# Preparing each chunk under the products of the chunk before it, in an attention kernel with unfold and fold

**Profile.** The page is one execution under the profiler, slowest core; times in us unless marked ns, Lnnn a source line. Parts: engine busy times, 40 slices in busy tenths (PEclk is TensorE's granted clock), DMA queues, the critical chain, the costliest instruction groups (busy, mean ns, idle before and its releaser), DMA issues.

```text
span 1644.9 us, 55727 instructions; the slowest of 8 cores (1633.0 to 1644.9 us)
## 1 busy us (share of the span) xinstructions
PE 1447.4 (88%) x23466; PEld 596.2 (36%) x23466; DVE 1271.6 (77%) x2567; ACT 1138.0 (69%) x2037; POOL 334.2 (20%) x380
## 2 busy tenths in 40 slices
PE   3799899999979999999989699989989999997498
PEld 1523333333323443333333233433333333332166
DVE  4689888689758888788888588888888897783243
ACT  2247777678758778788887577787788787786110
POOL 3411210103034203201221303222122050510000
PEclk9868999799989999999999799999999999998699
DMA  3221111133213113121132322132111143124210
GB/s 112 87 64 33 43 57 33 49 106 93 85 49 117 56 53 94 54 60 36 50 93 63 98 67 80 53 90 88 34 52 58 51 118 93 31 81 102 59 51 6
DMA packets 89212, 110.95 MB, mean 67 GB/s; under 512 B 35810, under 2 KB 61018, under 8 KB 88833
## 3 DMA queue, kind: packets, MB, share of 16 engines
q1 hardware_dynamic: 87233, 106.99, 22.3%
q10 hardware_dynamic: 1728, 0.39, 0.1%
HBM read 80.77 MB, written 25.97 MB: 65 GB/s over the span
## 4 chain that ended last, share of the span: by engine, by line
PE 51%; DVE 23%; issue 9%; ACT 8%; DMA 5%; SPq 3%; POOL 1%; ACTq 0%; DVEq 0%; POOLq 0%
DVE mxs L1612 15%; PE wsum L1072 13%; PE score L1061 12%; PE aux L987 6%; ACT Pt L1313 5%; PE aux L1015 5%; PE aux L1038 4%; PE score L1228 3%; PE two L1050 2%; DMA t_pad<-tnew 1%; ACT Vall L1304 1%; PE aux L959 1%; SPq L487 1%; DVE qn L1598 1%; DVE nw L1571 1%
## 5 line engine op out<-in xcount | busy, mean ns | idle before, releaser
L1612 DVE TENSOR_REDUCE mxs<-two 128x1 f32<-128x512 f32 x1536 | 998.3, 681 | 211.7 <-PE two L1050 208.5
L1313 ACT ACTIVATE Pt<-score,escale 128x512 f32<-128x512 f32 x1536 | 960.1, 690 | 270.4 <-PE score L1061 265.7
L1050 PE MATMUL two<-K,Q 54*32 54x512 f16 x6144 | 531.5, 397 | 41.5 <-DVE mxs L1612 39.2
L1061 PE MATMUL score<-Q,K 56*32 56x512 f16 x6144 | 504.6, 392 | 49.1 <-ACT Pt L1313 47.5
L1072 PE MATMUL wsum<-Pt,Vh 128*32 128x256 f32 x6144 | 503.9, 400 | 24.9 <-issue 21.1
L1061 PEld LDWEIGHTS score<-Q,K 56*32 56x32 f16 x6144 | 122.0, 89 | 345.4 <-ACT Pt L1313 190.8
L1072 PEld LDWEIGHTS wsum<-Pt,Vh 128*32 128x32 f32 x6144 | 123.6, 109 | 293.8 <-issue 234.8
L1855 POOL COPY Vh<-Vall 128x144 f32<-128x144 f32 x96 | 29.6, 309 | 816.3 <-PE wsum L1072 760.4
L1050 PEld LDWEIGHTS two<-K,Q 54*32 54x32 f16 x6144 | 128.5, 89 | 118.6 <-DVE mxs L1612 115.0
L987 PE MATMUL aux<-x_split,w_split 128*128 128x512 f32 (+1 forms) x308 | 108.3, 448 | 2.5 <-ACT rstd L1285 2.5
L1873 POOL TENSOR_TENSOR OPc<-OPc,Rb 120x396 f32<-120x396 f32 (+2 forms) x66 | 66.4, 1044 | 142.3 <-DMA tq<-t_pad 142.3
(11 more groups left out here) (194 smaller groups left out, 970.7 us busy)
## 6 DMA issues: line engine op xcount, KB each, us to landing
qkp<-parts SPq DMA_DIRECT2D x48, 256.0 KB, 2.2
o_pad<-On SPq DMA_DIRECT2D x384, 20.6 KB
blocks<-t_pad SPq DMA_DIRECT2D x112, 65.8 KB, 2.3
blocks<-t_pad SPq DMA_DIRECT2D x56, 131.5 KB, 2.7
Q<-qkp SPq DMA_DIRECT2D x96, 72.0 KB
K<-qkp SPq DMA_DIRECT2D x96, 72.0 KB
Rb<-rden_pad SPq DMA_DIRECT2D x36, 185.6 KB
blocks<-t_pad SPq DMA_DIRECT2D x28, 197.2 KB, 2.8
```

The lines of the kernel that those rows point to most:

```text
L1050: last = mm(ring_bank(at)[32 * j:32 * j + 32, :], Q6[rows, b, i * P + 32 * j:i * P + 32 * j + 32], K6[rows, b, half * BANK:(half + 1) * BA ...
L1061: last = mm(score_bank(at)[32 * j:32 * j + 32, :], K6[rows, b, i * P + 32 * j:i * P + 32 * j + 32], Q6[rows, b, half * BANK:(half + 1) * B ...
L1313: act.activation(Pt[:, i % 4, half * BANK:(half + 1) * BANK], score_bank(2 * (KT * n + i) + half)[:, :], ACT.Exp, scale=escale[:, n // (SP ...
L1612: dve.tensor_reduce(mxs[:, n % 2, half, i:i + 1], ring_bank(ring(n, e)), AX_X, ALU.max).then_inc(max_done, 1)
```

**Old kernel.**

| | before |
|---|---|
| time, median of 3 runs | 1648.55 us (1644.25 to 1711.72) |
| profiled execution, its own time | 1646.71 us |
| its span, slowest core | 1644.9 us |
| busy TensorE / VectorE / ScalarE / GpSimd | 88% / 77% / 69% / 20% |
| row maxima, VectorE L1612 | 1536 x 681 ns |
| exponentials, ScalarE L1313 | 1536 x 690 ns |
| query and key products, TensorE L987 | 308 x 448 ns |
| value products, TensorE L1015 | 630 x 283 ns |
| matmuls of 1/std's spread, TensorE L959, in the loop | 672 x 273 ns (median) |
| chain of waits, by engine | TensorE 51%, VectorE 23%, issue 9%, ScalarE 8%, DMA 5%, SyncE's queue 3% |

**Reference program.**

```python
C, H, W, K, HEADS, SF = 32, 64, 64, 3, 8, 4
D = C * K * K            # 288 rows of the unfolded image
E = D // 2               # 144
DH = E // HEADS          # 18
N = H * W                # 4096 tokens, in SF = 4 spans of 1024

def layernorm_cols(cols, g, b):
    mu = mean(cols over D); var = var(cols over D)
    return (cols - mu) / sqrt(var + 1e-05) * g + b

def emha(x, wr, br, wqkv, we, be):
    t = (wr @ x + br).T
    q, k, v = split(t @ wqkv.T, 3)           # heads and spans apart
    attn = softmax(q @ k.T * SCALE)          # [1024, 1024] per head and span
    return we @ (attn @ v) + be

t = group_norm(x)
for layer in range(3):
    cols = unfold(t)                          # [288, 4096]
    cols = emha(layernorm_cols(cols, ln_g, ln_b), ...) + cols
    t = fold(cols)                            # sum of the nine shifted taps
y = x + elu(conv3x3(t)) ...
```

**Modification.** Chunk `g` now has two tables of slots. `READ[g]` starts its reading part (squares, sums, high and low parts, `stats`, `inverse_std`), and `FORM[g]` its forming part (`spread_rstd`, products, scaling, stores). `READ[g]` is `FORM[g - 1]`, except for the first chunk in the loop and the first of each layer, which start 12 slots ahead of their own `FORM`. A tile's seven products are issued in two blocks of 3 and 4. Folds take two buffers of inputs in turn, the old image rows are loaded apart from them, and fold, load, weight and bias slots move. A head's values have three buffers in place of two. The diff, cut to its core:

```diff
-THIRDS = ((0, 1), (2, 3), (4, 5, 6))
+HALVES = ((0, 1, 2), (3, 4, 5, 6))
...
-CHUNK_SLOT = (180, 207, 234, 266, 298, 330, 362, 394)
-BEGIN = {CHUNKS * u + c: LAYER_SLOTS * (u - 1) + CHUNK_SLOT[c]
-         for u in range(LAYERS) for c in range(CHUNKS) if CHUNKS * u + c >= LEAD}
-BEGIN.update({3: 6, 4: 42, 5: 69, 6: 109})
-CHUNK_SPAN = 32
+FORM_SLOT = (190, 212, 246, 270, 306, 335, 366, 387)
+FORM = {CHUNKS * u + c: LAYER_SLOTS * (u - 1) + FORM_SLOT[c]
+        for u in range(LAYERS) for c in range(CHUNKS) if CHUNKS * u + c >= LEAD}
+FORM.update({3: 18, 4: 50, 5: 84})
+FORM_SPAN = 20
+FIRST_READ = 12
+READ = {g: at - FIRST_READ if g == LEAD or g % CHUNKS == 0 else FORM[g - 1] for g, at in FORM.items()}
+READ_SPAN = 21
...
-STATS_AT = 4
-SPREAD_AT = 12
-QK_AT = (14, 15, 16, 18, 19, 20)
-REST_AT = 22
-V_AT = (28, 29, 25, 26)
-TAKE_AT = (30, 27)
-SCALE_AT = (17, 21, 24)
...
+SQUARE_AT, SUMS_AT, HIGH_AT, LOW_AT, STATS_AT = (2, 3, 4), 2, (7, 8, 12), 9, 10
+CHAIN_AT = tuple(2 * q + half for q, half in (
+    (11, 0), (12, 0), (12, 1), (13, 1), (15, 0), (15, 1), (16, 0), (17, 0), (18, 0), (18, 1), (19, 0), (19, 1), (20, 0)))
+FIRST_SQUARE_AT, FIRST_SUMS_AT, FIRST_HIGH_AT, FIRST_LOW_AT, FIRST_STATS_AT = (0, 1, 2), 0, (2, 3, 4), 3, 4
+FIRST_CHAIN_AT = tuple(range(10, 23))
+IMAGE_AHEAD, FIRST_IMAGE_AHEAD = 6, 7
+SPREAD_AT = 0
+QK_AT = (2, 3, 6, 7)
+REST_AT = 12
+V_AT = (18, 19, 15, 16)
+TAKE_AT = (19, 16)
+SCALE_AT = (5, 9, 14)
...
-FOLD_SLOT = (169, 186, 240, 304)
-LAST_THIRD = 229
-LOAD_SLOT = (142, 173, 206, 270)
-NORM_SLOT = (147, 175, 211, 275)
+FOLD_SLOT = (164, 170, 234, 291)
+LAST_FOLDS = (180, 190, 229)
+LOAD_SLOT = (142, 150, 206, 270)
+NORM_SLOT = (147, 155, 211, 275)
...
-WEIGHT_SLOTS = (37, 39, 41, 43, 100, 102, 104, 106)
+WEIGHT_SLOTS = (39, 41, 43, 45, 71, 73, 75, 77)
...
-        Vh = sb("Vh", [P, 2, KT, 32])
+        Vh = sb("Vh", [P, 3, KT, 32])
...
-        OPc = sb("OPc", [WIDE_K, 2, PLANE_ROWS, PAD])
-        Rb = sb("Rb", [NR + ODD, 2, PLANE_ROWS, PAD])
+        OPc = [sb(f"OPc{i}", [WIDE_K, 2, PLANE_ROWS - 1 + i, PAD]) for i in range(2)]
+        Rb = [sb(f"Rb{i}", [NR + ODD, 2, PLANE_ROWS - 1 + i, PAD]) for i in range(2)]
...
             def load_fold(p):
...
-                need(sp, fold_ready, p)
-                need(sp, cov_done, p)
+                need(sp, fold_ready, p - 1)
...
+            def load_old(p):
...
+                need(sp, cov_done, p)
...
                 sp.dma_start(tq[:, 0:4, :], t_pad[u, :, row + 1:row + 17, :]
-                             .rearrange("c (j y) x -> j c (y x)", j=4)).then_inc(post_in, 16)
+                             .rearrange("c (j y) x -> j c (y x)", j=4)).then_inc(tq_in, 16)
...
-                    if slot == begun(p) + (8 if p % SPLIT == 1 else 6):
+                    if slot == begun(p) - 5:
+                        load_old(p)
+                    if slot == begun(p) + 6:
                         store_new(p)
-                for g, at in BEGIN.items():
-                    if slot == at - 5:
+                for g in READ:
+                    if slot == image_load(g):
                         load_image(g)
...
             def stats(g, bank, folded=0):
...
-                else:
+                elif alone(g):
                     pe.wait_ge(vt_used, 2 * g)
                     need(pe, new_ready, folded)
...
+                else:
+                    pe.wait_ge(qn_ready, 3 * (g - 1) + 2)
...
             def spread_rstd(g, bank, folded=0):
...
+                if g >= LEAD:
+                    pe.wait_ge(vt_used, 2 * g)
...
             def qkv_rest(g):
...
+                if g >= LEAD and g + 1 < UNITS and not alone(g + 1):
+                    pe.wait_ge(pre_step, 13 * (g + 1) + 1)
...
-                need(pool, pv_done, KT * (n - 1))
+                need(pool, pv_done, KT * (n - 2))
...
-                    for g, q in active(slot):
-                        if 5 <= q < 12 and 2 * (q - 5) + half < 13:
-                            inverse_std(g, 2 * (q - 5) + half, aux)
+                    for first, chain_at in ((True, FIRST_CHAIN_AT), (False, CHAIN_AT)):
+                        for g, q in reading(slot, first):
+                            if 2 * q + half in chain_at:
+                                inverse_std(g, chain_at.index(2 * q + half), aux)
```

More of the change, by code:

```diff
@@ L168, in begun @@
 def begun(fold):
-    if fold == LAYERS * SPLIT - 2:
-        return LAYER_SLOTS * (LAYERS - 1) + LAST_THIRD
+    if fold >= SPLIT * (LAYERS - 1) and fold % SPLIT < len(LAST_FOLDS):
+        return LAYER_SLOTS * (LAYERS - 1) + LAST_FOLDS[fold % SPLIT]
     return LAYER_SLOTS * (fold // SPLIT) + FOLD_SLOT[fold % SPLIT]
@@ L180, in folds_before, with fold_loads, image_loads, forming @@
     return sum(begun(f) < slot for f in range(LAYERS * SPLIT))
-def fold_dmas(folds):
-    return FOLD_DMAS * folds + folds // SPLIT
+def fold_loads(fold):
+    return 16 * FOLD_DMAS * (fold // 2 + 1)
+def image_loads(folds):
+    return 16 * (folds + folds // SPLIT)
 def stores(folds):
     return folds + folds // SPLIT
-def active(slot):
-    return [(g, slot - at) for g, at in BEGIN.items() if 0 <= slot - at < CHUNK_SPAN]
+def alone(g):
+    return g == LEAD or g % CHUNKS == 0
+def forming(slot):
+    return [(g, slot - at) for g, at in FORM.items() if 0 <= slot - at < FORM_SPAN]
+def reading(slot, first):
+    return [(g, slot - at) for g, at in READ.items() if 0 <= slot - at < READ_SPAN and alone(g) == first]
+def image_load(g):
+    return max(1, READ[g] - (FIRST_IMAGE_AHEAD if alone(g) else IMAGE_AHEAD))
 def ring(n, e):
@@ L330, in preact_block @@
         sums = imgA[:, :].rearrange("p (i n) -> p i n", i=2)
-        st = sb("st", [P, 2, P])
+        st, nw = (late_img[:, 3 * BANK + at:3 * BANK + at + 2 * P].rearrange("p (i n) -> p i n", i=2) for at in (0, 2 * P))
         var = sb("var", [P, P])
@@ L441, in preact_block @@
         on_stored = [sem(f"on_stored{i}") for i in range(2)]
-        post_in = sem("post_in")
+        post_in = [sem(f"post_in{i}") for i in range(2)]
+        tq_in = sem("tq_in")
         cov_done = sem("cov_done")
@@ L803, in _ @@
                         load_fold(p)
[L804 removed]
+                    if slot == begun(p) - 5:
+                        load_old(p)
+                    if slot == begun(p) + 6:
                         store_new(p)
[L806 to L807 removed]
+                for g in READ:
+                    if slot == image_load(g):
                         load_image(g)
[L809 removed]
+                for g, q in forming(slot):
                     if q in STORE_AT:
@@ L983, in qkv @@
                 w = wc[g // CHUNKS]
-                for m in THIRDS[i]:
+                for m in HALVES[i]:
                     a, b = PRODUCTS[m]
@@ L1018, in v_tokens, with fold @@
                     last.then_inc(vt_ready, 1)
-            def fold(p, part, projected, started=0):
+            def fold(p, part, projected):
                 u, high = p // SPLIT, FOLD_HIGH[p % SPLIT]
@@ L1106, in queries_keys @@
                 for t in tiles:
-                    for i in range(3):
+                    for i in range(2):
                         qkv(g, t, i)
@@ L1172, in _ @@
                     if 0 <= slot - begun(p) < 4:
[L1173 to L1178, removed]
+                        before = sum(at + TAKE_AT[0] < begun(p) for at in FORM.values()) + LEAD
+                        fold(p, slot - begun(p), before)
+                for first, at in ((True, FIRST_STATS_AT), (False, STATS_AT)):
+                    for g, q in reading(slot, first):
+                        if q == at:
+                            stats(g, aux, folds_before(slot))
                 if slot in VALUE_SLOTS:
@@ L1404, in _ @@
                     take_v(LEAD - 1, 1 - VALUE_SLOTS.index(slot - 1))
[L1405 to L1410, removed]
+                for g, q in forming(slot):
+                    if q == SPREAD_AT:
                         take_rstd(g, aux[:, :])
@@ L1417, in _ @@
                         take_v(g, TAKE_AT.index(q))
+                for first, squares_at, high_at in ((True, FIRST_SQUARE_AT, FIRST_HIGH_AT), (False, SQUARE_AT, HIGH_AT)):
+                    for g, q in reading(slot, first):
+                        if q in squares_at:
+                            square(g, squares_at.index(q))
+                        if q in high_at:
+                            image_high_part(g, high_at.index(q))
                 if slot == CONV_SLOT + 1:
@@ L1900, in _ @@
             values(0)
+            values(1)
             for slot in range(SLOTS):
                 n, i = slot // KT, slot % KT
[L1903 to L1909, removed]
+                if i == 2 and n + 2 < STEPS:
+                    values(n + 2)
+                for first, sums_at, low_at in ((True, FIRST_SUMS_AT, FIRST_LOW_AT), (False, SUMS_AT, LOW_AT)):
+                    for g, q in reading(slot, first):
+                        if q == sums_at:
+                            chunk_sums(pool, g)
```

(6 more changed lines are left out.)

91 lines of the change are left out of this document (44 added, 47 removed).

**Estimate beforehand.** No single engine was taken to set the pace in the attention loop; SyncE's queue order set the end at layer changes. 1648.6 less 25 (layer changes) and 10 (chunk preparation) gave about 1613 us, between 1590 and 1640.

**Outcome.** The kernel now needs 3.1% less time.

The changed kernel takes 1595.25 us (median of 4 runs, 1589.49 to 1602.66) against 1647.06 us before: 51.8 us less, a ratio of 0.9693 with a 95% interval of 0.9641 to 0.9746. Ratios in this document leave out executions in which one die ran slower than the other at a lower clock (without the one of 1711.72 us the median of before is 1645.57 us and the difference 50.3 us); medians of a kernel with few runs may hold such executions, and then the undisturbed times are given, and for one control further down the times of its cores 0 to 3.

The account below looks back on a forecast made before the run.

Parts of the forecast that it names:

- faster by over 2%: Whole kernel: the outcome given a chance of 0.53, beside 0.43 for within 2% and 0.04 for slower by over 2%.
- 25 us at the two layer changes: Stretches beside the layer changes: of 29 us that waits cost by VectorE's lost work, 25 us were taken as won.
- the placing of the chunks' preparation: Chunk slots: squares, statistics and 1/std steps move under the products, half a microsecond for some 20 chunks, 10 us.
- The named cause: Layer changes: second fold's loads precede the store in SyncE's queue, which lands 8.89 and 8.70 us later; part of 25 us.
- The way to the other side: Chunk slots: products, 1/std steps and scaling wait on one PSUM bank, 2 us for 20 chunks, 40 us, near 1654 us.

Follow-up runs that it names:

- control: Against the 1635 us kernel (fold part alone, ScalarE's work as before): rest of products and third scaling one slot later; 1630.86 to 1635.61 us undisturbed, ratio 0.9918.

**Why the prediction was right, and where its sizes were off.**

The prediction was 1613 us, in a range of 1590 to 1640, with "faster by over 2%" the likeliest; the kernel took 1595.25 us, 51.8 us less than the 1647.06 us of before. Direction and range held. The slot numbers below count VectorE's row maxima, which it takes 16 slots ahead of the loop's slot of the same number. Its sum was 25 us at the two layer changes and 10 us for the placing of the chunks' preparation, 35 in all. Measured by stretches of slots the three gains were 22.1 us at the changes, 23.8 in the chunk stretches and 10.7 in a place for which the sum had no term.

**The layer changes.** It was said that 25 of 29 us of lost VectorE time there would be won. The stretches of slots around the two changes shrank from 71.9 to 59.8 us and from 71.5 to 61.5 us: 22.1 us, so the size held. The named cause, the place of the second fold's loads, was at work where it was looked for: with the fold buffers, early loads and third value buffer alone, and the chunks where they were, the two groups of 16 slots that stall fell from 42.0 and 41.7 us to 31.3 and 32.2, 20.2 us. But 8.7 us of that came back in the group ahead of each (29.8 and 29.8 to 32.2 and 36.1 us), so the changes as a whole gained 11.4 us. In the group ahead of the second change TensorE ran at half clock for 11.9 us (median of cores) and in the kernel before not at all; the prediction has no such term. The rest of the 22.1 needed the chunk part: with the chunks packed closer in that kernel, the last of a layer 12 slots ahead, the second change fell from 68.3 to 58.1 us, with a granted clock of 1.00 in place of 0.78 in its first 16 slots. Why the clock fell there is open. The Trainium skill, page "DMA: Bandwidth & Descriptors", section "Two DMAs through the same engine are not ordered", asks that the issuing engine waits for the first DMA's semaphore before it issues one that depends on it; by that rule, the trace agrees: SyncE waits between the store and the image read in both kernels, 9.0 us before (446.09 to 455.06) and 3.7 us after (423.35 to 427.05). The rule makes that wait necessary, and the change only shortens it.

**The chunk part.** Moving a chunk's squares, statistics and 1/std under the products of the chunk before was put at half a microsecond for each of some 20 chunks, 10 us. This is the term that was mis-sized. In the two stretches with the chunks of the later layers, 14 of which are now read under another, the time fell by 12.0 and 11.8 us, 1.7 us for each of the 14; in the first layer nothing was won (+1.0 us). Busy times there hardly changed (VectorE 319.83 and 320.39 us in slots 464 to 672); the waits did. Over the span ScalarE waited for scores 265.7 us before and 191.7 us after, VectorE for its products 208.5 and 168.3 us. The prediction priced the room by TensorE's 3.4 idle us in 40 and not by these waits, in which VectorE, ScalarE and TensorE are short of time in turn.

**The last layer.** The sum had no term for it, and 10.7 us were won in slots 672 to 736. There GpSimd stood for 23.19 us for a fold's loads, with the copy of a head's values behind it in its program, and TensorE waited for the copy. With a third buffer and the copy one step earlier about 6 us of it go, whether the fold is loaded early (103.4 to 103.9 us for the stretch) or late (104.6; GpSimd then still stood for 23.98 us), against 110.1 before. The other 4 us came with the chunks' new places: the last chunk ends earlier and leaves less work in the stretch, and with closer packing alone it took 98.7 us, against 99.4 in the changed kernel.

**The way to the other side.** Steps of 1/std, scaling and products under one another were feared to cost 2 us a chunk on the shared bank, 1654 us in all. Such a cost, if there was one, did not outweigh the gain in the changed kernel. At other positions it did: with eight chunks read under the products and everything else left in its old slot, the kernel took 1640 to 1641 us where its control took 1631 to 1636, and slots 208 to 736 took 949.2 us where they had taken 940.9. There the granted clock fell, from 1.00 to 0.81 in slots 224 to 256 of one core, but time was also lost in slots with hardly more time at half clock (3.1 us in slots 224 to 240). How much is the clock and how much the waits that were feared was not parted.

**The main cause of the 51.8 us.** About a quarter is the fold part (two buffers of fold inputs, earlier loads, a third buffer of values): alone, with all else as before, it took 1635 us (0.9899 of before), 12 us less. About three quarters, 40 us (1635 to 1595), came only with the chunk part as a whole, that is with reading under the products and closer packing at once, and the fold, load and weight slots that move with them. With ScalarE's small work placed as the changed kernel places it, the fold part alone gained nothing (1647 us, 1.0005 of before), so counted that way the chunk part brings all of it. Neither of its two halves does it alone: slots 208 to 736 took 955.8 us before, 944.7 with the fold part, 940.3 with closer packing added, 949.2 with eight chunks under the products added (its control: 940.9), and 912.5 in the changed kernel. Products in two blocks and not three bring nothing (1591.63 us with three), nor do the earlier first folds (1596.2 us with later ones). Two limits stay. The packing without overlap could be made 12 slots closer, not the changed kernel's 19, and the overlap at old positions held 8 of 14 chunks, so how the 32.2 us between 944.7 and 912.5 split between the two at full strength is not shown. And putting four chunks with room ahead of them back by themselves cost nothing in those slots (912.7 us), so what gains is most likely the other ten, whose spacing of 21 to 31 slots mostly is not possible without overlap; that last step is argued, not run.

**What to carry to other kernels.**

When busy times leave each engine a tenth to a third idle and the waits between engines are many and short, look at these waits too when you price a re-ordering, and not only at the idle time of the busiest engine; here they fell by 74 and 40 us of two engines' time while the busy times stayed. Moving work under other work paid here when the room that it freed was then used; with everything else at fixed positions it cost 8 us in the chunks' slots. Look at the granted clock beside the time: a stall that was removed came back in part as time at half clock in the slots ahead of it. On an engine that runs its program in order, look at what stands behind a wait for a DMA: a small copy there can hold up TensorE.

**What the runs showed of the hardware.**

Less load in some slots went with a lower clock. With eight chunks' preparation moved under the products of the chunk before and nothing put in its place, TensorE's time at half clock in the two chunk stretches rose from 11.9 us (cores 0 to 3 of the kernel without the move) to 47.8 (median of eight). By the loop's own slot numbers, falls that the kernel without the move does not have begin at slots 232 to 233, 299, 363 and 394 to 395, each within two slots of where a moved preparation had begun (234, 298, 362, 394), in 12, 5, 3 and 6 of the 16 cases of a core and a layer. But in 11 of 16 a fall begins at 280 to 282, in slots that had taken work on, and in 11 of 16 at 338 to 339, which had lost none (2 of 8 without the move). The Trainium skill, page "TensorE: Matmul & The Clock Gate", section "What's actually happening", puts it as "the default state is throttled, and activity releases the throttle"; by that rule, the trace agrees for the first four, at the lower of the two levels, 1.2 GHz, and the other falls show that the load of the slot alone does not tell where the clock falls.

A stall that was removed brought such a fall elsewhere. With the second fold's loads early, TensorE ran at half clock for 6.8 and 13.7 us in the 16 slots ahead of the two old stalls, and with the same loads late, not at all; the early loads gained 8.6 us in each stall and lost 4.2 and 6.7 us ahead of it.

ScalarE's order within a slot cost time for the same work. With the 1/std spread taken up in the same slot in which TensorE makes it, and the squares one to a slot, the two fold buffers, early loads and third value buffer alone had a median core of 1634.0 us; with both as before it had 1622.7 us, for the same instructions. Most groups of 16 slots with chunk work were 1.1 us longer. The changed kernel has the slower order too; what it costs there was not run.
